# A reordered lead-in of a conditioned transformer block on one core

**Trace summary.** How to read it: one execution, slowest core, us unless ns; L and a number is a source line. 1 busy time by engine, 2 the same in 40 slices (tenths; PEclk the granted TensorE clock), 3 DMA queues, 4 the chain that set the end, 5 groups by cost and what they waited for, 6 DMA issues and landing times.

```text
span 154.1 us, 4975 instructions
## 1 busy us (share of the span) xinstructions
PE 145.9 (95%) x1941; PEld 116.5 (76%) x1941; DVE 98.8 (64%) x290; ACT 91.6 (59%) x215; POOL 82.6 (54%) x238
## 2 busy tenths in 40 slices
PE   7988798999999999999999999999999999999992
PEld 2666566687877778788878887776799889888882
DVE  6579899478698698898788888863263443111102
ACT  3057975477888585496477568558942652562240
POOL 7107741744685973682780883647658777412110
PEclk9999999999999999999999999999999999999999
DMA  2892350004720049100100000000000111110111
GB/s 72 245 268 56 96 189 4 22 16 137 195 79 18 19 98 210 34 7 4 28 5 4 24 7 0 6 0 4 0 0 4 40 40 38 43 38 0 38 38 38
DMA packets 11832, 8.35 MB, mean 54 GB/s; under 512 B 1097, under 2 KB 11138, under 8 KB 11810
## 3 DMA queue, kind: packets, MB, share of 16 engines
q1 hardware_dynamic: 11810, 8.05, 19.6%
HBM read 6.23 MB, written 1.20 MB: 48 GB/s over the span
## 4 chain that ended last, share of the span: by engine, by line
PE 78%; DVE 12%; issue 2%; ACT 2%; DMA 2%; SPq 2%; ACTq 0%; DVEq 0%
PE upper L1224 13%; PE upper L926 9%; PE lower L917 8%; PE upper L907 7%; PE lower L977 6%; PE upper L898 6%; PE upper L977 5%; PE upper L867 3%; DVE nm L725 3%; PE upper L933 2%; PE lower L954 2%; DVE nm L731 2%; DMA k<-kt 2%; PE lower L943 2%; PE upper L910 2%
## 5 line engine op out<-in xcount | busy, mean ns | idle before, releaser
L506 ACT ACTIVATE ex<-lower 128x1024 f32<-128x1024 f32 x32 | 31.0, 1020 | 23.0 <-PE lower L917 23.0
L725 DVE TENSOR_REDUCE nm<-upper 128x4 f32<-128x512 f32 x32 | 20.6, 685 | 6.6 <-PE upper L910 6.6
L1224 PE MATMUL upper<-w,hg 128*128 128x144 f32 (+2 forms) x160 | 21.3, 286 | 0.0
L1224 PEld LDWEIGHTS upper<-w,hg 128*128 128x128 f32 (+2 forms) x160 | 20.2, 189 | 0.6
L731 DVE TENSOR_REDUCE nm<-upper 128x8 f32<-128x1024 f32 x16 | 19.4, 1215 | 0.0
L556 ACT ACTIVATE hg<-lower 128x256 f32<-128x256 f32 (+1 forms) x21 | 7.9, 382 | 16.9 <-PE lower L978 16.7
L926 PE MATMUL upper<-ex,vp 128*32 128x128 f32 x512 | 17.3, 276 | 0.4 <-DVE nm L725 0.4
L372 POOL TENSOR_TENSOR km<-kt,few 128x768 f32<-128x768 f32 x6 | 8.8, 1468 | 15.2 <-ACT kt L528 15.2
L907 PE MATMUL upper<-km,qt 32*128 32x384 f32 x128 | 14.8, 531 | 1.1 <-DVE qa L739 0.6
L835 DVE TENSOR_TENSOR fr<-upper,gates 128x144 f32<-128x144 f32 x16 | 4.7, 305 | 16.3 <-PE upper L1224 16.2
L926 PEld LDWEIGHTS upper<-ex,vp 128*32 128x32 f32 x512 | 13.0, 109 | 2.6 <-issue 0.9
(11 more groups left out here) (161 smaller groups left out, 337.0 us busy)
## 6 DMA issues: line engine op xcount, KB each, us to landing
gates<-gate_d SPq DMA_DIRECT2D x1, 1152.0 KB, 7.4
out_x<-yo SPq DMA_DIRECT2D x7, 144.0 KB, 1.9
gates<-gate_d SPq DMA_DIRECT2D x1, 864.0 KB, 6.3
xs<-in_x SPq DMA_DIRECT2D x4, 144.0 KB, 2.6
xs<-in_x SPq DMA_DIRECT2D x2, 288.0 KB, 5.7
bl<-left_d SPq DMA_DIRECT2D x1, 512.0 KB, 4.9
qt<-kt SPq DMA_DIRECT2D x6, 64.0 KB
k<-kt SPq DMA_DIRECT2D x24, 9.0 KB
```

The costliest lines, as they stand in the source:

```text
L506: nc.scalar.activation(ex[:, b % 2, 2 * i:2 * i + 2, :], lower[:, 2 * i:2 * i + 2, :], ACT.Exp, scale=SCALE).then_inc(ex_ready, 1)
L725: nc.vector.tensor_reduce(nm[:, r, TILE * j + MROW:TILE * j + MROW + 4], bank(4 + j).rearrange("p (h m) -> p h m", h=4), AX.X, ALU.max, ne ...
L1224: mm = nc.tensor.matmul(bank(6 + b)[:, 0:D], hg[0:n, g % 2, c, b * N:(b + 1) * N], w2[0:n, c, :], start=(c == 0), stop=(c == NCH - 1))
```

**Timings so far.**

| what | value |
|---|---|
| runs | 156.97, 155.79, 155.9 us |
| profiled execution, its own time | 156.13 us |
| its span | 154.1 us |
| TensorE busy | 145.9 us (95%) |
| VectorE busy | 98.8 us (64%) |
| ScalarE busy | 91.6 us (59%) |
| GpSimd busy | 82.6 us (54%) |
| chain that ended last | PE 78%, DVE 12%, issue 2%, ACT 2%, DMA 2%, SPq 2% |

**Task.**

```python
ada = silu(t_emb) @ w_ada + b_ada
shift_a, scale_a, gate_a, shift_f, scale_f, gate_f = split(ada, 6, axis=-1)
x = x + gate_a[:, None, :] * attn(modulate(ln(x), shift_a, scale_a), w_qkv, b_qkv, w_proj, b_proj)
h = modulate(ln(x), shift_f, scale_f)
h = gelu(h @ w_fc1 + b_fc1) @ w_fc2 + b_fc2
return x + gate_f[:, None, :] * h
```

**Change tried.** The lead-in is ordered anew. Group 0 is normalised, turned and modulated one batch at a time, and its chunks are made in the order keys, queries, fourth heads. Groups 0 and 1 both use the float32 left rows; the small product that spread the left shift and scale is gone, and the trip through DRAM is made in two halves (`left_d`, `bl`), the first of them early. Normalisations 1 and 2, the last step of silu and the slots' ones move from VectorE to GpSimd, the zeros of `wf` too, and the first load of `w_ada` is issued by ScalarE. Cut to its core:

```diff
 SP
-            sp.dma_start(wa[:, :, 0:2 * D], w_ada[:, :, 0:2 * D]).then_inc(wa_in[0], 16)
+            sp.wait_ge(wf_zero, 1)
             sp.dma_start(wf[0:2 * LEFT, :], w_few).then_inc(wf_in, 16)
...
             x_load(3)
+            left_rows_out(0)
             x_load(4)
             x_load(5)
             left_rows_load(1, C_P, C_F)
+            left_rows_in(0)
...
 POOL
+            nc.gpsimd.memset(wf[:, :], 0.0).then_inc(wf_zero, 1)
...
+            pool.wait_ge(silu_step, 2)
+            nc.gpsimd.tensor_tensor(ct[:, 0, :], cs[:, 0, :], ce[:, 0, :], ALU.mult).then_inc(silu_ready, 1)
+            nc.gpsimd.tensor_tensor(ct[0:CBIAS, 1, :], cs[0:CBIAS, 1, :], ce[0:CBIAS, 1, :], ALU.mult).then_inc(silu_ready, 1)
+            for b in range(GB):
+                pool.wait_ge(ve_first, b + 1)
+                nc.gpsimd.tensor_tensor(rs[:, b:b + 1], ve[:, b:b + 1], mhalf[:, 0:1], ALU.pow).then_inc(rs_first, 1)
+            for r in range(VRING):
+                nc.gpsimd.memset(slots(r)[:, :, :, HD], 1.0).then_inc(slots_set, 1)
...
-            rstd(0)
             rstd(1)
-            pool.wait_ge(first_ready, 1)
-            left_parts(1)
+            normalise_first(1)
+            weight_adds(0)
+            weight_adds(1)
             rstd(2)
-            for step in range(4):
-                weight_adds(step)
+            normalise_first(2)
+            pool.wait_ge(bl_in[0], 16)
             left_parts(2)
+            weight_adds(2)
+            weight_adds(3)
 ACT
+            act.dma_start(wa[:, :, 0:2 * D], w_ada[:, :, 0:2 * D]).then_inc(wa_in[0], 16)
...
+            modulate_first(0, bank(1)[:, 0:N])
+            left_rows_copy(0, bank(0)[0:B, 448:448 + 2 * LEFT])
+            modulate_first(1, bank(2)[:, 0:N])
...
-            nc.scalar.activation(bl_first[:, :, :].rearrange("p b w -> p (b w)"), bank(0)[:, 0:FIRST * 2 * LEFT],
-                                 ACT.Copy).then_inc(first_ready, 1)
             weight_casts(0)
             weight_casts(1)
...
             modulate(1, bank(1))
-            left_copy(1)
+            left_first(1, bank(2)[0:LEFT, 0:GT])
             weight_casts(2)
-            weight_casts(3)
             exponents(0)
+            queries_copy(1)
             keys_copy(1)
-            queries_copy(1)
             modulate(2, bank(1))
             left_copy(2)
+            weight_casts(3)
 DVE
-            keys_first(0, tok(0), bank(6)[:, 0:N])
             mask_first(0, bank(5))
             statistics(1)
-            statistics(2)
-            dve.wait_ge(rs_ready, 2)
-            normalise(1)
+            keys_first(0, tok(0), bank(6)[:, 0:N])
...
             row_maxima(0, lambda: mask_first(1, bank(2)))
+            sums(2)
             add_maxima(0)
-            dve.wait_ge(rs_ready, 3)
-            normalise(2)
+            statistics(2)
             row_maxima(1)
...
             add_maxima(1)
-            keys_first(1, slice(0, GT), bank(4)[:, 0:GT])
-            nc.vector.memset(hg[96:97, :, NCH - 1, :], 1.0).then_inc(set_by_dve, 1)
-            dve.wait_ge(slots_set, 1)
-            for r in range(VRING):
-                nc.vector.memset(slots(r)[:, :, :, HD], 1.0).then_inc(set_by_dve, 1)
+            keys_first(1, slice(0, GT), bank(6)[:, 0:GT])
+            dve.wait_ge(slots_set, 1 + VRING)
+            statistics(3)
             values_copy(0)
-            statistics(3)
 PE
-                left, w = (hlf[:, t], wf[:, C_V:C_P]) if b < GB else (hl[:, p, t], wl[:, C_V:C_P])
+                left, w = (hlf[:, b * N:(b + 1) * N], wf[:, C_V:C_P]) if b < FIRST else (hl[:, p, t], wl[:, C_V:C_P])
...
+            first_chunk(0, 1, C_K, bank(5)[:, 0:N], k0_done)
             pe.wait_ge(wqv_in, 16)
-            first_chunk(0, C_Q, bank(7)[:, 0:N], q0_done)
-            pe.wait_ge(spread_ready, 1)
...
+            first_chunk(0, 1, C_Q, bank(7)[:, 0:N], q0_done)
+            first_chunk(0, 1, C_B, bank(6)[:, 0:N], b0_done)
+
+            def fourth_of_first():
+                pe.wait_ge(both0_copied, 1)
+                pe.wait_ge(fourth_keys, 1)
...
             pe.wait_ge(km0_ready, 1)
-            pe.wait_ge(both0_copied, 1)
-            pe.wait_ge(fourth_keys, 1)
             pe.wait_ge(q0_copied, 1)
+            fourth_of_first()
             scores_q(0)
...
             scores_k(0)
-            pe.wait_ge(wl_ready, 1)
+            pe.wait_ge(max_ready, 4)
+            first_chunk(2, 4, C_K, bank(4)[:, 0:GT], k_done)
             pe.wait_ge(max_ready, 5)
-            chunk(1, C_K, bank(5)[:, 0:GT], k_done)
-            chunk(1, C_B, bank(4)[:, 0:GT], b_done)
+            first_chunk(2, 4, C_Q, bank(5)[:, 0:GT], q_done)
             pe.wait_ge(max_ready, 6)
             pe.wait_ge(ex_ready, 1)
             turn_maxima(1)
-            pe.wait_ge(wl_ready, 2)
-            chunk(1, C_Q, bank(6)[:, 0:GT], q_done)
+            first_chunk(2, 4, C_B, bank(6)[:, 0:GT], b_done)
```

More of the change, by code:

```diff
@@ L107, in build @@
         gate_r = sb("gate_r", [B, 2 * D])
-        bl = sb("bl", [P, B, 4 * LEFT])
+        bl = [sb(f"bl{f}", [P, B, 2 * LEFT]) for f in range(2)]
         gates = sb("gates", [P, B, 2 * D])
-        ones = sb("ones", [B, P])
-        spread = sb("spread", [B, FIRST, 2 * LEFT])
-        bl_first = sb("bl_first", [P, FIRST, 2 * LEFT])
         xs = sb("xs", [P, B, D])
@@ L158, in build @@
         x_in = [sem(f"x_in{i}") for i in range(len(LOADS))]
-        left_out, bl_in, gate_out = sem("left_out"), sem("bl_in"), sem("gate_out")
+        left_out, bl_in, gate_out = [sem(f"left_out{f}") for f in range(2)], [sem(f"bl_in{f}") for f in range(2)], sem("gate_out")
         gates_in = [sem("gates_in0"), sem("gates_in1"), sem("gates_in2")]
@@ L165, in build @@
             "silu_exp", "silu_step", "silu_ready", "ada_done", "mod_ready", "rows_ready"))
-        spread_ready, spread_done, first_ready = sem("spread_ready"), sem("spread_done"), sem("first_ready")
+        wf_zero, xt_first, xn_first, ve_first, rs_first = (sem(n) for n in (
+            "wf_zero", "xt_first", "xn_first", "ve_first", "rs_first"))
         f1_mod_done, gates_done, gates_copied = sem("f1_mod_done"), sem("gates_done"), sem("gates_copied")
@@ L233, in rows, with slots @@
             return slice(TILE * j, TILE * (j + 1))
+        def slots(r):
+            v = vp[:, r, :].rearrange("p (j w) -> p j w", w=VSTEP)[:, :, 0:QUADS * TILE]
+            return v.rearrange("p j (a x) -> p a j x", x=TILE)
         @block.sync
@@ L279, in fourth_heads, with gates_load @@
                         sp.dma_start(k4[dst:dst + HD, p, :], kt[src:src + HD, p, 1, :]).then_inc(fourth_in, 16)
+            def gates_load(i, f, lo, hi):
+                src = gate_d[lo:hi, f * D:(f + 1) * D]
+                sp.dma_start(gates[:, lo:hi, f * D:(f + 1) * D], bass.AP(tensor=src.tensor, offset=src.offset,
+                             ap=[[0, P], [2 * D, hi - lo], [1, D]])).then_inc(gates_in[i], 16)
             sp.wait_ge(fourth_set, 1)
@@ L323, in _ @@
             nc.gpsimd.memset(mhalf[:, :], -0.5).then_inc(ones_set, 1)
+            nc.gpsimd.memset(vp[:, :, :].rearrange("p r w -> p (r w)"), 0.0).then_inc(slots_set, 1)
+            pool.wait_ge(silu_step, 2)
+            nc.gpsimd.tensor_tensor(ct[:, 0, :], cs[:, 0, :], ce[:, 0, :], ALU.mult).then_inc(silu_ready, 1)
+            nc.gpsimd.tensor_tensor(ct[0:CBIAS, 1, :], cs[0:CBIAS, 1, :], ce[0:CBIAS, 1, :], ALU.mult).then_inc(silu_ready, 1)
+            pool.wait_ge(ones_set, 1)
+            for b in range(GB):
+                pool.wait_ge(ve_first, b + 1)
+                nc.gpsimd.tensor_tensor(rs[:, b:b + 1], ve[:, b:b + 1], mhalf[:, 0:1], ALU.pow).then_inc(rs_first, 1)
             nc.gpsimd.memset(zeros[:, :], 0.0).then_inc(ones_set, 1)
@@ L328, in _, with normalise_first @@
             nc.gpsimd.memset(nm[:, :, :].rearrange("p r w -> p (r w)"), 0.0).then_inc(ones_set, 1)
-            nc.gpsimd.memset(vp[:, :, :].rearrange("p r w -> p (r w)"), 0.0).then_inc(slots_set, 1)
+            pool.wait_ge(slots_set, 1)
+            for r in range(VRING):
+                nc.gpsimd.memset(slots(r)[:, :, :, HD], 1.0).then_inc(slots_set, 1)
             pool.wait_ge(ones_set, 6)
+            def normalise_first(g):
+                for b in range(g * GB, (g + 1) * GB):
+                    pool.wait_ge(rs_ready, g)
+                    ins = nc.gpsimd.tensor_scalar(xn[:, g, b % GB, :], xs[:, b, :], mv[:, b, 0:1], rs[:, b:b + 1],
+                                                  ALU.subtract, ALU.mult)
+                ins.then_inc(xn_ready, 1)
             def rstd(g):
                 c = slice(g * GB, (g + 1) * GB)
-                pool.wait_ge(ve_ready, g + 1)
+                pool.wait_ge(ve_ready, g)
                 nc.gpsimd.tensor_tensor(rs[:, c], ve[:, c], mhalf[:, 0:GB], ALU.pow).then_inc(rs_ready, 1)
@@ L344, in left_parts @@
             def left_parts(G):
[L346 to L349, removed]
+                ph, g, p, n = G // GROUPS, G % GROUPS, G % RING, G - 2
```

(123 more changed lines are left out.)

81 lines of the change are left out of this document (37 added, 44 removed).

**Estimate beforehand.** No one engine was taken to bound the first 24.69 us, then almost wholly TensorE. The values product 0.3 to 0.6 us earlier, less 0.18 us per value row, was put at 0.3 us net: 155.6 us, range 154.1 to 157.0.

**Effect.** Run time stayed within half a per cent, up by 0.40%.

The changed kernel takes 156.54 us, the median of 21 runs, and the kernel before 155.88 us beside it: a ratio of 1.0040 with a 95% interval of 1.0022 to 1.0059. The change makes the kernel about 0.6 us slower.

A forecast was written before the change was run, and what follows sets the result against it.

The forecast's parts named there:

- the first values product: End of the lead-in, at 24.69 us before the change: forecast to start 0.3 to 0.6 us earlier.
- the gain that was to pay for it: VectorE behind the first scores: normalisations of 0.62 and 0.80 us go to GpSimd, maxima of batches 0 and 1 0.7-0.9 us earlier.
- about 1.0 us of dearer chunks on TensorE: Key, fourth-head and query chunks of batches 2 and 3: float32 left rows at 0.43 instead of 0.11 us each.
- the copy of the fourth heads' keys: Lead-in, ahead of the first values product: at 20.80 us before the change, forecast between 20.6 and 21.1.
- The two added left-row operations on ScalarE: ScalarE ahead of scores_k(0): two more left-row operations, named as a cost with no size given.
- the stretch behind the copy: From that copy to the first values product: 0.48 us memset and slot memsets gone, but group 3's statistics ahead of the values' copy.
- Up to the first scores I expect nothing: Start-up: warm-up and modulation product still end near 7.5 us, and the scores start close to the present 11.15.
- The value rows: Value rows of batches 2 and 3, now float32: an estimated 0.18 us more of TensorE each.
- The way to be slower that I had named: GpSimd's one queue makes the third turn late, delaying unit 0 whole: near 157.2 us; slower by over 1% had chance 0.17.

**Why the prediction was wrong.**

I had forecast 155.6 us, a little faster than 155.9, and the kernel became slower, 156.54 against 155.88. The time lay within the range given (154.1 to 157.0), the direction did not.

**The main cause is the float32 pair for the left rows of batches 2 and 3.** With one bf16 part in its place, and all else of the change kept, the kernel took 155.87 us, as the kernel before, where the change took 156.54. In two traces that started alike, both in the changed order, the pair made the first values product 0.80 us later. Its worth in the measured time, about 0.6 us, is known only loosely, as the two intervals just overlap (0.9975 to 1.0028 without the pair, 1.0022 to 1.0059 with it).

**The step that failed is the gain that was to pay for it.** Two normalisations, 0.62 and 0.80 us, were to leave VectorE, the maxima of batches 0 and 1 to start 0.7 to 0.9 us earlier, and about 1.0 us of dearer chunks on TensorE "mostly" to give that back. So I had the copy of the fourth heads' keys between 20.6 and 21.1 us, 0.2 earlier to 0.3 later than its 20.80. The traces start differently, so the copy is counted from the last product of the start-up, the left product of the modulation. In the changed order, in a trace with a start nearer to that of the kernel before (with eight idle copies added on ScalarE, which leave the lead-in as it is), it came 0.7 us later (22.03 - 7.80 = 14.23 against 20.80 - 7.28 = 13.52). The cost arrived nearly as I had sized it: three chunks with 0.43 instead of 0.11 us each for the left half, and with the one bf16 part in place of the pair the copy stood at 13.41, 0.82 us earlier. The gain did not arrive: those 13.41 us are only 0.11 us less than before. The maxima started 0.23 and 0.10 us earlier (5.28 and 9.77 us behind the left product, 5.51 and 9.87 before): with VectorE free, they waited for the scores themselves, 1.35 us in the first case. I had removed an engine's work without asking what would end last in its place. The two added left-row operations on ScalarE, which I had named without a price, held TensorE for 0.36 us before the second scores of batch 0 (`scores_k(0)`).

**The price of the pair hangs on the order, too.** The change had put the fourth-head chunk last of the three, and the copy stood 0.45 us waiting for it. Added to the kernel before, where that chunk is the second, the same pair cost 0.36 us up to the first values product, not 0.80 (measured ratio 1.0025, with an interval that just reaches 1). That the place of the chunk makes this difference is argued from the waits; no run moved it alone.

**What came as said** is the stretch behind the copy: with the 0.48 us memset and the slot memsets gone from VectorE, the first values product starts 3.52 us behind the copy instead of 3.89. So that product came 0.34 us later, where I had forecast it 0.3 to 0.6 us earlier. Without the pair it came 0.45 us earlier than before.

**"Up to the first scores I expect nothing" missed 0.2 us.** The first scores came 4.08 us behind the left product in that trace, 3.87 before. The first keys were ready earlier, but all scores waited 1.0 us for the fourth heads' keys, whose chunk had become the last.

**The value rows cost less than the 0.18 us each that I estimated:** the two steps in which they stand grew by 0.02 and 0.08 us. My sum was also wrong as it stood: 0.3 to 0.6 us of gain less twice 0.18 is between -0.06 and 0.24 us, not 0.3.

**What I did not see at all is a pause on ScalarE.** In unit 1 of the changed kernel the step from one values product to the next grew from 5.99 to 6.31 us, because ScalarE stood 0.32 us longer before a copy for which everything was ready. Eight one-column copies far ahead of it took the pause away (6.01 us), and three of them in the kernel before brought one of 0.16 us there (6.15 us).

**The terms add up as far as the fourth values product, not to the end.** At a like start the way to the first values product is 0.34 us longer than before, the pause adds 0.32, the value rows 0.08: 0.74 us. Further on, between the values products of units 5 and 6, TensorE waits for a transfer of fourth heads' keys, 0.26 us in the kernel before and not visibly in the changed one, so that about 0.25 us comes back; with the eight copies it waits 0.51 us. By the last values product the changed kernel's trace is 0.71 us behind, 0.2 of it from its early start; measured was 0.66. With the eight copies it is 0.87 us behind, so that the pause costs measured time is not shown. Without the pair it is 0.47 us ahead, where no difference was measured. The start varied by 1.55 us between traces, more than any of these terms.

**The way to be slower that I had named did not occur.** I feared that GpSimd, with the two normalisations, would be late with the third turn, the transposition of group 2. In the changed kernel the turn of its left parts (20.91 us) followed the turn of the main rows (20.69 us) without a wait.

**What to carry to other kernels.**

Work taken off an engine is worth only the distance to the next thing that would have ended the wait, so look for that one in the trace before counting the work as gain. When a change trades preparation for dearer products, ask which product the next engine waits for, and think twice before putting that one last behind the others. Compare two traces from the last event that a varying start touches, not from zero: counted from zero the slower kernel here looked 0.3 us faster at its first values product. And carry the sum to the end of the trace: a later wait, here for a transfer, can take back what an earlier stage won or lost.

**What the runs showed of the hardware.**

The moment at which TensorE goes from 1.2 to 2.4 GHz at the start is not set by TensorE's program alone. With the same 12 warm-up products from 1.04 us on, the left product of the modulation stood at 6.25, 6.46, 7.79 and 7.80 us in the four traces with the changed start, and the spans were 153.7, 153.9, 154.1 (with the cheaper left rows) and 155.4 us. These are four kernels that differ elsewhere; that the moment changes from run to run of one kernel no trace shows. The granted clock reads 1.00 throughout the first 8 us in the profile of both kernels, because the trace's records of it begin only with the rise, at 4.16 us in the changed kernel and at 5.80 us in the kernel before; until then the pace of the products tells the level, 0.43 us against about 0.21. The Trainium skill, "TensorE: Matmul & The Clock Gate", Part 1, says that the number of slow products varies from run to run for one kernel; the traces here fit that, with 1.55 us between the earliest and the latest left product.

An engine can pause for 0.16 to 0.32 us at a place of its instruction stream that nothing in the program marks, and adding a few instructions far ahead moves the place. The profile names no releaser for it, and what the engine does in that time stays open. The Trainium skill, "Runtime: NRT & Kernel Launch", section "Instruction fetch mechanics", says that each engine's instructions are fetched in blocks while it runs, and that the cost of crossing a block is mostly hidden. The traces hold transfers of instructions, without the engine's name. One of 8 KB begins at 35.17 us in the changed kernel, 0.65 us behind the end of the pause, and one at 35.68 us in the kernel before with three copies, 0.75 us behind; with eight copies one begins at 30.18 us and none follows the place of the old pause. But the kernel before has one at 35.56 us too, where no pause shows at these copies. So a crossing fits, but it is not shown; if the pause is one, it was not hidden on the critical path.
